# Zero rows under the short operands of TensorE, and a new order of calls, in a decoder layer on eight cores

## What was changed

Two things. Operands of 8 and 16 rows get zero rows beneath them: `bpart` and `bsel` go from 8 to 128 rows, `nmr` and `selc` from 16 to 72, and `nm2`, which is transposed into `nmr`, from 16 to 72 columns. GpSimd fills `bpart` and `nm2` with zeros at the start. And the calls in the lists of all engines stand in another order; most move by one to four places. The core of the diff:

```diff
+MROWS = 72
-        selc = sb("selc", [16, 8], BF16)
+        selc = sb("selc", [MROWS, 8], BF16)
-        bpart = sb("bpart", [8, D], F16)
-        bsel = sb("bsel", [8, 4], F16)
+        bpart = sb("bpart", [P, D], F16)
+        bsel = sb("bsel", [P, 4], F16)
-        nm2 = sb("nm2", [P, 2, 16], BF16)
-        nmr = sb("nmr", [16, 2, P], BF16)
+        nm2 = sb("nm2", [P, 2, MROWS], BF16)
+        nmr = sb("nmr", [MROWS, 2, P], BF16)
-        ps_m = ps_z[0:16, 0:64].bitcast(BF16)
+        ps_m = ps_z[0:MROWS, 0:64].bitcast(BF16)
...
 # SyncE
             load_x(0)
+            load_taps()
+            load_x(1)
+            load_masks()
             load_window()
+            load_ctx(1)
             load_biases()
-            load_x(1)
             stage(0)
             load_ctx(0)
-            load_taps()
-            load_masks()
             stage(1)
-            load_ctx(1)
             stage(2)
-            stage(3)
             stage(4)
             stage(5)
+            stage(3)
...
 # GpSimd
+            def all_zeros():
+
+                prep.link(pool.memset(bpart[:], 0.0))
+                prep.link(pool.memset(nm2[:], 0.0))
+                assert prep.k == PG_ZERO
...
             all_ones()
+            all_zeros()
             lengths(0)
             lengths(1)
+            split_low(0)
             ctx_low(0)
-            split_low(0)
             weights(0)
             split_low(1)
+            weights(1)
+            rstd_traj(0)
+            unit_half()
             ctx_low(1)
...
 # ScalarE, around the fifth unit
             mid_norm(0, 0)
...
             att_exp(4, 0)
             att_exp(4, 1)
-            mid_norm(0, 0)
+            att_exp(4, 2)
             mid_norm(0, 1)
-            att_exp(4, 2)
-            quantise(4)
             att_evict(4)
...
             att_evict(5)
+            quantise(4)
...
 # VectorE
-                stt(bpart[:], bhigh, bm[:, 0:1], braw, ALU.mult, ALU.subtract).then_inc(bias_v, 1)
+                dve.wait_ge(prep_g, PG_ZERO)
+                stt(bpart[0:8], bhigh, bm[:, 0:1], braw, ALU.mult, ALU.subtract).then_inc(bias_v, 1)
...
             magnitudes(1)
-            blends(1)
+            diff_low(1)
             coefficients(0)
-            diff_low(1)
             own_low(0)
             weights_low(0)
+            blends(1)
...
 # TensorE
-                mm(ps_k[t], bsel[:, 1:2].to_broadcast([8, P]), bpart[:], start=True, stop=False)
+                mm(ps_k[t], bsel[:, 1:2].to_broadcast([P, P]), bpart[:], start=True, stop=False)
-                    mm(o, bpart[:, f], bsel[:, 2:3].to_broadcast([8, S]), start=True, stop=False)
+                    mm(o, bpart[:, f], bsel[:, 2:3].to_broadcast([P, S]), start=True, stop=False)
-                mm(ps_q[b][t], bsel[:, 0:1].to_broadcast([8, P]), bpart[:], start=True, stop=False)
+                mm(ps_q[b][t], bsel[:, 0:1].to_broadcast([P, P]), bpart[:], start=True, stop=False)
-                    mm(dst, selc[:, row:row + 1].to_broadcast([16, P]), nmr[:, u % 2], start=start, stop=False,
+                    mm(dst, selc[:, row:row + 1].to_broadcast([MROWS, P]), nmr[:, u % 2], start=start, stop=False,
-                mm(bank, bsel[:, 3:4].to_broadcast([8, P]), bpart[:], start=True, stop=False)
+                mm(bank, bsel[:, 3:4].to_broadcast([P, P]), bpart[:], start=True, stop=False)
...
             proj_v(0)
+            heads_k(0, 0, 0)
             traj_sum(1, 0)
             traj_sum(1, 1)
-            proj_x1T(0, 0)
-            proj_x1T(0, 1)
-            heads_k(0, 0, 0)
             heads_k(0, 0, 1)
             heads_k(0, 1, 0)
             heads_k(0, 1, 1)
+            proj_x1T(0, 0)
+            proj_x1T(0, 1)
...
             ffn_up(0, 4)
+            hid_maxT(0, 0)
             ffn_up(0, 5)
             ffn_up(0, 6)
+            hid_maxT(0, 1)
+            x_transposed(1, 0)
             ffn_up(0, 7)
...
 # constants
-    sel = np.concatenate([np.eye(8), np.eye(8)]).astype(np.float32)
-    bsel = -np.concatenate([np.eye(4), np.eye(4)]).astype(np.float16)
+    sel = np.concatenate([np.eye(8), np.eye(8), np.zeros((MROWS - 16, 8))]).astype(np.float32)
+    bsel = -np.concatenate([np.eye(4), np.eye(4), np.zeros((P - 8, 4))]).astype(np.float16)
```

More of the change, by code:

```diff
@@ L282, in decoder_layer @@
         PV_NORM, PV_GT = 3, 5
-        PG_LEN, PG_ONES, PG_IDENT = 4, 5, 6
+        PG_LEN, PG_ONES, PG_ZERO, PG_IDENT = 4, 5, 7, 8
         WV_SUM, WV_SCALE = 1, 3
@@ L378, in _ @@
             stage(8)
+            stage(9)
             stage(10)
-            stage(9)
             stage(11)
@@ L488, in _ @@
             all_ones()
+            all_zeros()
             lengths(0)
             lengths(1)
+            split_low(0)
             ctx_low(0)
-            split_low(0)
             weights(0)
             split_low(1)
+            weights(1)
+            rstd_traj(0)
+            unit_half()
             ctx_low(1)
-            rstd_traj(0)
-            weights(1)
-            unit_half()
             split_low(2)
@@ L751, in _ @@
             squares(1)
-            bias_high()
+            own_high(0)
+            traj_tanh(1)
             diff_high(1)
-            traj_tanh(1)
             traj_exp(0)
-            ctx_high(0)
-            own_high(0)
             weights_high(0)
             split_high(0)
+            ctx_high(1)
             window_high(0)
+            bias_high()
+            ctx_high(0)
             traj_exp(1)
@@ L764, in _ @@
             weights_high(1)
-            split_high(2)
-            split_high(3)
-            ctx_high(1)
             window_high(1)
-            traj_norm(0)
             proj_high("k", 0, 0)
             proj_high("k", 0, 1)
+            split_high(2)
+            weight_mean(0)
+            traj_norm(0)
+            heads_even("k", 0, 0)
+            heads_even("k", 0, 1)
+            proj_high("k", 1, 0)
+            split_high(3)
+            heads_even("k", 1, 0)
+            proj_high("k", 1, 1)
             proj_high("x", 0, 0)
             proj_high("x", 0, 1)
[L774 to L780, removed]
             weight_mean(1)
             weight_mean(2)
-            weight_mean(3)
+            traj_norm(1)
             proj_high("q", 0, 0)
             proj_high("q", 0, 1)
+            heads_even("k", 1, 1)
             heads_even("q", 0, 0)
-            heads_even("k", 1, 1)
-            proj_high("x", 1, 0)
             heads_even("q", 0, 1)
+            weight_mean(3)
             att_rowmax(0)
-            proj_high("x", 1, 1)
             att_exp(0, 0)
@@ L795, in _ @@
             att_rowmax(1)
+            proj_high("x", 1, 0)
+            proj_high("x", 1, 1)
             att_evict(0)
@@ L802, in _ @@
             quantise(2)
+            att_evict(1)
+            att_rowmax(2)
+            att_high(0)
             proj_high("q", 1, 0)
-            att_rowmax(2)
             proj_high("q", 1, 1)
-            att_evict(1)
             att_exp(2, 0)
-            att_high(0)
-            heads_even("q", 1, 0)
             att_exp(2, 1)
             att_exp(2, 2)
-            heads_even("q", 1, 1)
+            heads_even("q", 1, 0)
             att_rowmax(3)
             quantise(3)
+            att_evict(2)
+            att_exp(3, 0)
             att_high(1)
-            att_exp(3, 0)
+            heads_even("q", 1, 1)
             att_exp(3, 1)
-            att_evict(2)
             att_exp(3, 2)
@@ L827, in _ @@
             weight_mean(7)
+            mid_norm(0, 0)
             att_exp(4, 0)
             att_exp(4, 1)
-            mid_norm(0, 0)
+            att_exp(4, 2)
             mid_norm(0, 1)
-            att_exp(4, 2)
-            quantise(4)
             att_evict(4)
@@ L837, in _ @@
             att_exp(5, 0)
+            x_high(0)
             att_exp(5, 1)
             att_rowmax(6)
+            att_exp(5, 2)
             att_high(4)
-            att_exp(5, 2)
+            x_transposed(0, 0)
+            x_transposed(0, 1)
             att_exp(6, 0)
-            x_high(0)
             att_evict(5)
+            quantise(4)
             att_exp(6, 1)
             att_exp(6, 2)
-            x_transposed(0, 0)
-            x_transposed(0, 1)
+            up_centre(0, 0)
+            att_rowmax(7)
+            up_centre(0, 1)
+            att_high(5)
             att_evict(6)
-            att_rowmax(7)
-            quantise(5)
             att_exp(7, 0)
             att_exp(7, 1)
-            up_centre(0, 0)
             att_exp(7, 2)
-            up_centre(0, 1)
-            att_high(5)
-            att_high(6)
+            quantise(5)
+            quantise(6)
             att_evict(7)
             up_centre(0, 2)
+            up_centre(0, 3)
+            att_high(6)
             att_high(7)
-            up_centre(0, 3)
-            quantise(6)
+            quantise(7)
             silu(0, 0)
-            quantise(7)
+            silu(0, 1)
             up_centre(0, 4)
@@ L869, in _ @@
             up_centre(0, 5)
-            silu(0, 1)
```

(188 more changed lines are left out.)

## The computation

```
x = LN(x + trajectory(x, G))            # window of 8 differences, softmax over 256 guides
x = LN(x + attention(x, ctx))           # 16 heads of 32, causal, biases bq bk bv bp
x = LN(x + ffn(x))                      # 512 -> 2048 -> 512
# x, ctx: (16, 256, 512), G: (256, 512)
def xattn(q, k, v, ...):
    qh = q @ Wq.T + bq; kh = k @ Wk.T + bk; vh = v @ Wv.T + bv
    qh, kh, vh = (t.reshape(B, 16, S, 32) for t in (qh, kh, vh))   # no transpose
    attn = softmax(where(causal, -inf, qh @ kh^T / sqrt(32)))
    return (attn @ vh).reshape(B, S, 512) @ Wp.T + bp
def bit_linear(x, w):                   # rows of x to int8 by their maxima, w to -1, 0, 1
    ...
def ffn(x):
    h = silu(depthwise_conv(bit_linear(x, w1), 3 taps, bias))
    return bit_linear(h, w2)
```

## Where the time went without the edit

| What | Value |
|---|---|
| median of 3 runs | 223.21 us (222.3 to 223.71) |
| the profiled execution | 222.79 us |
| its span, slowest core | 221.0 us |
| spans of the 8 cores | 217.8 to 221.0 us |
| busy PE, PEld | 185.1 us, 120.8 us |
| busy DVE, ACT, POOL | 147.6 us, 151.3 us, 55.5 us |
| share of the chain that ended last | PE 73%, DVE 13%, ACT 6%, DMA 4% |

### Its profile

The page is one execution under the profiler, slowest core; times in us unless marked ns, Lnnn a source line. Parts: engine busy times, 40 slices in busy tenths (PEclk is TensorE's granted clock), DMA queues, the critical chain, the costliest instruction groups (busy, mean ns, idle before and its releaser), DMA issues.

```text
span 221.0 us, 3978 instructions; the slowest of 8 cores (217.8 to 221.0 us)
## 1 busy us (share of the span) xinstructions
PE 185.1 (84%) x1530; PEld 120.8 (55%) x1530; DVE 147.6 (67%) x312; ACT 151.3 (68%) x215; POOL 55.5 (25%) x85
## 2 busy tenths in 40 slices
PE   0259298999999999999999889999959998469960
PEld 0237173475757486647554557784647997344420
DVE  0385868715721479286866857569799989993971
ACT  2463839851789275797896989958888584375652
POOL 0103296987460000001212110021300001703342
PEclk9999759999999999999999999999999999959995
DMA  5999952250504000057640000000000000000022
GB/s 114 276 338 271 307 182 90 102 190 3 193 9 184 0 0 3 0 186 221 218 141 0 4 0 3 4 0 3 0 0 0 3 1 0 0 3 0 0 95 95
DMA packets 9026, 17.89 MB, mean 81 GB/s; under 512 B 1064, under 2 KB 2600, under 8 KB 8496
## 3 DMA queue, kind: packets, MB, share of 16 engines
q1 hardware_dynamic: 9008, 17.65, 25.2%
HBM read 16.60 MB, written 1.05 MB: 80 GB/s over the span
## 4 chain that ended last, share of the span: by engine, by line
PE 73%; DVE 13%; ACT 6%; DMA 4%; issue 2%; SPq 1%; POOL 0%; DVEq 0%; POOLq 0%; ACTq 0%
PE ps_y L1442 5%; PE ps_f L1643 5%; DVE work L1133 4%; PE ps_o L1584 4%; DMA work<-in_xn 4%; PE ps_y L1541 3%; PE ps_x L1643 3%; PE ps_f L1669 3%; PE ps_x L1669 3%; PE ps_o L1424 2%; PE ps_x L1611 2%; PE ps_f L1463 2%; PE ps_z L1424 2%; PE ps_f L1611 2%; PE ps_f L1372 2%; PE ps_x L1372 2%
## 5 line engine op out<-in xcount | busy, mean ns | idle before, releaser
L441 POOL TENSOR_TENSOR parts<-oT,parts 128x256 f16<-128x256 f32 x8 | 6.1, 763 | 73.7 <-ACT parts L525 73.7
L1070 DVE TENSOR_REDUCE nmax<-ps_x 128x2 f32<-128x512 f32 (+1 forms) x24 | 15.9, 683 | 5.5 <-PE ps_x L1517 5.1
L395 POOL TENSOR_TENSOR sm<-sm,halves 128x1 f32<-128x1 f32 (+1 forms) x14 | 9.7, 696 | 32.7 <-DVE sm L948 23.2
L449 POOL TENSOR_TENSOR work<-work,on 128x1024 f32<-128x1024 f32 x3 | 8.1, 2707 | 38.7 <-ACT on L525 38.7
L1643 PE MATMUL ps_f<-ctxb,w 128*128 128x256 f16 x128 | 15.2, 273 | 2.9 <-DVE work L1133 2.9
L541 ACT ACTIVATE q8a<-rawb,wsc 128x2048 int8<-128x2048 f32 x8 | 15.7, 1990 | 0.2 <-DVE wsc L932 0.2
L1133 DVE SCALAR_TENSOR_TENSOR work<-ps_f,taps,work 128x255 f32<-128x255 f32 x32 | 13.8, 476 | 2.1 <-ACT work L700 1.8
L535 ACT ACTIVATE junk8a<-rawb 128x2048 int8<-128x2048 f32 x8 | 15.2, 1901 | 0.0
L1643 PEld LDWEIGHTS ps_f<-ctxb,w 128*128 128x128 fp8e4 x128 | 12.2, 98 | 5.3 <-DVE work L1133 3.4
L921 DVE TENSOR_SCALAR w<-q8a 128x2048 fp8e4<-128x2048 int8 x8 | 9.7, 1216 | 4.6 <-ACT q8a L541 4.5
L1442 PE MATMUL ps_y<-parts,wv 128*128 128x256 f16 x96 | 11.9, 273 | 0.0
(11 more groups left out here) (265 smaller groups left out, 498.5 us busy)
## 6 DMA issues: line engine op xcount, KB each, us to landing
rawb<-in_w1T SPq DMA_DIRECT2D x4, 1024.0 KB, 5.6
rawb<-in_w2T SPq DMA_DIRECT2D x4, 1024.0 KB, 6.9
xin<-in_x SPq DMA_DIRECT2D x2, 512.0 KB, 6.3
work<-in_xn SPq DMA_DIRECT2D x2, 512.0 KB, 8.1
rawb<-in_WkT SPq DMA_DIRECT2D x1, 1024.0 KB, 10.5
ctxb<-in_ctxT SPq DMA_DIRECT2D x2, 512.0 KB, 13.3
rawb<-in_WvT SPq DMA_DIRECT2D x1, 1024.0 KB, 11.3
rawb<-in_WqT SPq DMA_DIRECT2D x1, 1024.0 KB, 15.1
```

What stands on the lines that cost most here:

```text
L395: return tt(dst, src, halves[:, e * TT:e * TT + src.shape[1]], ALU.pow)
L1070: dve.tensor_reduce(dst, ps_x[:, (3 * u + s) % 2].rearrange("p (g k) -> p g k", g=heads), AX.X, ALU.max).then_inc(d_mx, 1)
```

## Timing with the edit

Faster: a run takes 2.6% less time than it did.

| What | Before | After |
|---|---|---|
| median | 222.79 us (222.3 to 223.71, 4 runs) | 217.22 us (215.98 to 217.76, 4 runs) |
| ratio to before, 95% interval | 1 | 0.9737 (0.9679 to 0.9796) |
| span, slowest core | 221.0 us | 215.9 us |
| busy PE / DVE / ACT | 185.1 / 147.6 / 151.3 us | 178.1 / 146.4 / 150.0 us |

The kernel is 2.6% faster. Measured again, beside the kernel before, the ratio was 0.974 (0.9691 to 0.9789). TensorE is busy for 7.0 us less, the others for about as long as before.

A forecast was written before the change was run, and what follows sets the result against it. TensorE was taken to set the pace where the change acts, nearly without a break from 40 to 150 us. 223.2 - 6.5 (padding) - 2 (order) = 214.7 us; predicted 214.5, range 209.5 to 219.5.

The forecast's parts named there:

- the order: Early loads and attention: second batch of x split earlier, weight quantising moved behind the exponentials; about 2 us gained.
- the padding: Row maxima and bias calls: padding to 72 and 128 rows saves 7 to 9 us of TensorE's time, 6.5 counted.
- the row count: TensorE blocks of few rows: few rows themselves cost about 0.1 us each way; 96 follow 128 without a gap.
- loss to ScalarE: Where ScalarE then becomes the limit, some of TensorE's 7 to 9 us saved is lost; 6.5 counted.
- The first half: Early stage where TensorE waits: the second batch of x arrives and is split earlier; part of about 2 us.
- the step: New order of loads and weight quantising, in the early stage and attention: about 2 us gained.
- way to the other side: Late biases and second context tile delay first projections over 5 us, ScalarE returns nothing: about 224 us; within 1% 0.05, slower 0.02.
- The second half: Attention: quantising of weights moves behind the exponentials that attention waits for; part of about 2 us.
- second term: The new order, in early loads and attention: about 2 us subtracted from the time.

## Afterwards

### Why the prediction was right in size and wrong about the order

**The main cause: the padding.** The whole change made the kernel 2.6% faster, and the zero rows carry all of it. With the zero rows alone, in the old order of calls, the kernel took 215.34 us against 223.19, 7.8 us less. A call of 8 or 16 rows among calls of 96 and 128 costs TensorE about 0.1 us on the way in and 0.1 on the way out. With 72 rows a group of row-maximum calls repeats after 0.56 us instead of 0.76, and a bias call with its projection saves 0.21 us. The prediction named this cause and sized it at 7 to 9 us of TensorE's time, by 24 groups of row-maximum calls and 20 bias calls; 24 x 0.20 + 20 x 0.21 = 9.0 us is what the rows give, TensorE was busy for 8.4 us less (176.8 against 185.1), and 7.8 arrived. Its pace of 2.70 us for twelve calls of 512 columns had the gap on the way out in it; without it they take 2.59, a difference of only 0.02 us in a group of row-maximum calls. With zero rows under the maxima alone it was 3.8 us (219.24 us).

**What makes the cost is whether the call uses the array whole.** The prediction took it for the row count, since 96 rows follow 128 without a gap. With zero rows only up to 64 the kernel took 223.88 us and the group repeated after 0.76 us, as with 16. The Trainium skill, in "TensorEngine Tiling (Array Packing)", section "Tiling Modes", lists arrays of 64 and of 32 rows beside the whole one of 128, and says: "Changing tiling mode (not just tile) drains the TensorE". This case's traces agree with such a boundary: the gap stands at 16 and 64 rows and is gone at 72. That the short calls run in another mode was not seen in itself; it is inferred from the gap.

**The loss to ScalarE was put too high.** Of about 8 us the prediction let 6.5 arrive, since ScalarE is busy for 17.88 of 20 us from 100 to 120. The term that failed is this loss of 1.5 us: with the padding alone TensorE was busy for 8.4 us less and the time fell by 7.8, so 0.6 was lost. By the chains, 4.9 us were gained between the first row maxima and the last output projection, where 24 x 0.20 + 6 x 0.21 = 6.1 were counted. About 0.3 of the missing 1.2 was never there: three of the 24 groups come right behind calls with 32 columns of weights, and there the gap on the way in stays. The 16 such calls ahead of one of them take 0.76 us with the padding (84.31 to 85.07) and took 0.76 before (87.77 to 88.53). Whether the rest is lost to ScalarE was not shown.

**The order was forecast with the wrong sign.** It was to give 2 us: the second batch earlier, and the quantising of weights behind the exponentials. On top of the padding it cost 1.9 (217.22 against 215.34 us, ratios 0.974 and 0.9654), and without the padding 7.3 (230.53 us), most of it on cores that fell to the low clock in attention; in the profiled execution the two cores that kept the full clock there ended at 221.3 and 223.1 us, about 2 us over the mean core of the kernel before. The first half happened: the trajectory sums ended at 35.5 us instead of 38.2. But the step read only who gets earlier, and not who gets later for it. The first context tile now lands and is split behind the second tile and the first weight; TensorE stands 2.0 us for its low part, then runs below the full clock (0.59 and 0.55 granted, with 0.52 of 2 us busy just before), so that the first projection takes 4.28 us instead of 2.59. That turns a lead of 2.7 us into a lag of 0.7. The low clock is not an extra price of the order, though: the kernel before had its stretch earlier (0.50 from 28 to 32 us, where the changed kernel reads 0.98), so that 24 calls for the second batch took 5.28 us there and 4.08 after. About 1.2 of the 2.7 us of lead came from that, and was given back behind the wait. With the first tile put first again the kernel took 215.64 us, so this one exchange is 1.6 of the 1.9 us; it took away the wait and, in the profiled core, half of the time lost to the clock from 20 to 60 us (1.8 us for 3.4). The prediction's way to the other side named just this wait, at over 5 us; it was 2.0 us of waiting and 1.7 of low clock. The second half did not help either: around the fifth attention unit TensorE now waits 1.5 us for an exponential and 1.3 us for the weights' scale, 2.8 us in all, where it stood for 1.6 us with the padding alone (busy for 6.41 of the 8 us from 116 to 124) and for 1.4 in the kernel before.

**The sum came out near by two errors that cancel in part.** Forecast were 6.5 + 2 = 8.5 us, measured 7.8 - 1.9 = 5.9 by the medians of the separate runs and 5.6 by the change's own. The padding gave 1.3 us more than forecast and the order 3.9 less. The time of 217.22 us lay 2.7 over the likeliest one of 214.5 and inside 209.5 to 219.5, so a range of 10 us held a forecast whose second term had the wrong sign.

**What stays open.** With the first context tile first, the new order is 1.5 us ahead of the old one at 42 us and level with it at 81 us, both with the padding. In the traces TensorE stands 0.5 us of that for the low part of the V weights, which GpSimd makes, and 0.6 in front of the first row maxima; no run tried either, and the rest was not placed. Nor was it isolated why the new order without padding falls to the low clock in attention on some cores (four for all of 12 us in the profiled execution) while the padded kernel, with about the same idle time there, does not.

### What to carry to other kernels

Where TensorE is the limit, look for short calls (8, 16 and 64 rows here) between those of many rows and compare starts with starts; each block of them cost about 0.2 us here, and zero rows up to 72 or 128 took it away and added nothing: four calls of 128 columns took 0.22 to 0.24 us at 72 rows, the pace of the calls of 128 rows (2.59 us for 6,144 columns). When a list is reordered so that one input comes earlier, follow the input that was moved back to the first call that needs it. And count a stall of a saturated TensorE at more than its length if the granted clock falls behind it: behind 2.0 us of waiting, one projection took 1.7 us longer. But compare the clock over the whole stage before calling that a loss, since the kernel before had as long a stretch elsewhere.

### What the runs showed of the hardware that was not expected

- The boundary: a block of 64 rows cost as much as one of 16 (a group repeats after 0.76 us with either), and one of 72 nothing (0.56).
- Narrow weights do the same as few rows. Before, the transposes of the maxima (16 columns of weights, 128 rows) had a gap of 0.1 us on either side, as the one from 105.14 us, whose next call began at 105.29; at 72 columns, with the padding alone, the one from 124.05 is followed at 124.11. Where the calls of 32 columns that multiply the probabilities follow directly, as at 98.61 us before, the gap only moves behind the transpose: with the padding alone it starts at 94.20 us and they start at 94.35.
- The same slack can be followed by nothing or by about 12 us at or near the low clock. With the new order alone TensorE stood for 2.2 us of 120 to 132 us on cores 0 and 2 alike; core 0 then read 0.57 over 12 us and ended at 228.8 us, core 2 read 1.00 and ended at 221.3. Cores 1, 6 and 7 read 0.50 over the same 12 us. The Trainium skill, in "TensorE: Matmul & The Clock Gate", section "What's actually happening", has two levels of this clock, 1.2 and 2.4 GHz, and puts them down to how busy TensorE has been. The stretches that read 0.50 and 1.00 agree with the two levels.
- A stretch at the low clock can move instead of going away. Over 20 to 60 us the profiled cores of both kernels lost 3.4 us to it, before the change all of it ahead of 36 us and after it about half of it from 38 to 42.
